# Gram of a DLRM cross kernel: two matmuls of 64 rows and 160 columns in place of one of 128 rows and 320 columns

**Trace summary.** One profiled execution on the slowest core, in us unless ns is written; L12 is line 12 of the kernel. 1 busy time (PEld: TensorE's weight loads), 2 busy tenths in 40 slices (PEclk: granted clock), 3 DMA queues, 4 the chain that ended last, 5 costly groups with the idle time before them and its releaser, 6 DMA issues. The chain is left out here.

```text
span 1332.8 us, 20391 instructions
## 1 busy us (share of the span) xinstructions
PE 1286.1 (96%) x5584; PEld 972.5 (73%) x5584; DVE 1018.5 (76%) x759; ACT 1016.3 (76%) x3666; POOL 694.3 (52%) x715
## 2 busy tenths in 40 slices
PE   4789999999999999999999999999999999999988
PEld 4467777777787777877777777877778777777777
DVE  1367887788868888688877888678887888778991
ACT  1468887788877888688877888788886888688961
POOL 7468755466546556275554656366563756421200
PEclk9899999999999999999999999999999999999999
DMA  6423331222221221222211222222222222110100
GB/s 179 144 69 74 90 91 28 60 68 69 68 67 21 56 68 61 66 68 68 66 19 52 68 68 68 67 40 47 58 68 59 68 68 68 36 32 1 55 1 1
DMA packets 161835, 80.90 MB, mean 61 GB/s; under 512 B 139706, under 2 KB 146080, under 8 KB 161504
## 3 DMA queue, kind: packets, MB, share of 16 engines
q1 hardware_dynamic: 151316, 77.15, 22.1%
q0 software_dynamic: 10288, 2.74, 2.3%
q10 hardware_dynamic: 156, 0.24, 0.1%
HBM read 71.89 MB, written 8.20 MB: 60 GB/s over the span
## 5 line engine op out<-in xcount | busy, mean ns | idle before, releaser
L461 ACT ACTIVATE scaled<-ring,x0r 128x128 f32<-128x128 f32 x3456 | 965.0, 436 | 242.7 <-PE ring L731 213.8
L609 DVE TENSOR_REDUCE x<-scaled 128x64 f32<-128x2560 f32 x256 | 719.0, 2809 | 0.1
L727 PE MATMUL ring<-W1h,x1h 128*128 128x512 f32 (+1 forms) x1280 | 618.9, 484 | 20.1 <-DVE scaled L592 13.3
L731 PE MATMUL ring<-W1h,x1l 128*128 128x512 f32 (+1 forms) x1280 | 499.6, 390 | 0.0
L728 PE MATMUL ring<-W1l,x1h 128*128 128x512 f32 (+1 forms) x1280 | 498.4, 389 | 0.0
L592 DVE TENSOR_TENSOR scaled<-ring,x0r 128x512 f32<-128x512 f32 x384 | 262.1, 688 | 254.2 <-PE ring L731 247.5
L337 POOL DMA_INDIRECT emb<-in_tables,idx x320 | 311.7, 974 | 81.5 <-issue 74.1
L727 PEld LDWEIGHTS ring<-W1h,x1h 128*128 128x128 f32 x1280 | 241.9, 189 | 120.9 <-issue 48.2
L361 POOL TENSOR_TENSOR spread<-x0r,mask 128x320 f32<-128x320 f32 x128 | 94.6, 739 | 418.3 <-PE gram_ps L740 418.3
L728 PEld LDWEIGHTS ring<-W1l,x1h 128*128 128x128 f32 x1280 | 242.7, 190 | 86.8 <-issue 49.1
L349 POOL TENSOR_TENSOR shifted<-shifted 117x512 f32<-117x512 f32 (+1 forms) x217 | 276.7, 1298 | 43.8 <-DMA shifted<-rows 42.4
(11 more groups left out here) (66 smaller groups left out, 220.4 us busy)
## 6 DMA issues: line engine op xcount, KB each, us to landing
shifted<-rows SPq DMA_DIRECT2D x64, 468.0 KB
shifted<-rows SPq DMA_DIRECT2D x32, 702.0 KB
shifted<-rows SPq DMA_DIRECT2D x93, 78.0 KB
rows<-emb SPq DMA_DIRECT2D x96, 72.0 KB
emb<-in_tables,idx POOLq DMA_INDIRECT x320, 2.4
W<-in_w SPq DMA_DIRECT2D x2, 2496.0 KB, 12.5
WT_raw<-in_wt SPq DMA_DIRECT2D x1, 768.0 KB, 4.4
rows<-emb SPq DMA_DIRECT2D x32, 18.0 KB
```

What stands on the lines that cost most here:

```text
L461: last = nc.scalar.activation(scaled[:, i % 2, pair, :, j2], ring[u % RING][:, (f - a) * CROSS:(f - a + 1) * CROSS], ACT.Copy, scale=x0r[: ...
L609: nc.vector.tensor_reduce(x2[:, i % X2_RING, cols], scaled[:, i % 2, :, cols, :].rearrange("p q m j -> p m q j"), AX.XY, ALU.add).then_inc ...
L727: nc.tensor.matmul(dst, x1h[:, g % 2, c], W1h[:, w], start=True, stop=False)
L731: nc.tensor.matmul(dst, x1l[:, g % 2, c], W1h[:, w], start=False, stop=True).then_inc(unit_made, 1)
```

**Timings so far.**

| what | before |
|---|---|
| time, median of 3 runs | 1336.4 us (1336.22 to 1338.04) |
| the profiled execution | 1334.64 us, span 1332.8 us |
| TensorE matmuls (PE) busy | 1286.1 us, 96% of the span |
| VectorE (DVE) busy | 1018.5 us, 76% |
| ScalarE (ACT) busy | 1016.3 us, 76% |
| GpSimd (POOL) busy | 694.3 us, 52% |
| idle of ScalarE before its scaling (L461), ended by TensorE | 213.8 us |
| idle of VectorE before its scaling (L592), ended by TensorE | 247.5 us |
| idle of GpSimd before the masked copy (L361), ended by the Gram (L740) | 418.3 us |
| masked copy of 128x320 on GpSimd (L361) | 128 times, 739 ns each |
| copy of the Gram on ScalarE (L473) | 128 times, 501 ns each |
| mean granted clock of TensorE | 0.993 of full speed |

**Reference program.**

```python
for W in filters:                      # W: (39*39, 128), then (128*39, 128) twice
    z = jnp.einsum('bfd,bgd->bfgd', x0, xk).reshape(b, f * g, d)
    cur = jnp.einsum('bpd,pm->bmd', z, W)
    outs.append(cur)
    xk = cur
result = jnp.concatenate(outs, axis=1)
return jnp.sum(result, axis=-1)        # the sum over the 16 numbers
...
h = jnp.concatenate([z, dense_ctx], axis=1)
h = jnp.maximum(h @ W_top1 + b_top1, 0.0)
h = jnp.maximum(h @ W_top2 + b_top2, 0.0)
y = h @ W_top3
```

**Patch.** The slot's 8 batches are taken as two halves of 4 batches (64 rows each). The mask and the masked copy are half as wide, and the Gram is two FP32 matmuls, one from rows 0 to 63 and one from rows 64 to 127, each of 160 columns, each into its own PSUM bank: one beside the third layer's sum and the transposes' results, one in the Gram's bank. One copy on ScalarE takes both banks. Because one half now shares a bank with the transposes and the third layer, both sides get waits for the copies out of it, and the places of the transposes and of three Grams move.

```diff
@@ -56,21 +56,33 @@
 HIGH_X1_AT = (2, 9)
 LOW_X1_AT = (3, 0)
 SUM_X1_AT = (3, 2)
-TURN_X0R_AT = {1: (0, 5), 2: (4, 5), 3: (8, 5), 0: (12, 5)}
-COPY_X0R_AT = {1: (0, 6), 2: (4, 6), 3: (8, 6), 0: (12, 6)}
-
-GRAM_AT = {i: ((i + 2) % SLOTS, 3) for i in range(SLOTS)} | {1: (4, 4), 2: (4, 8)}
-COPY_GRAM_AT = {i: ((i + 2) % SLOTS, 6) for i in range(SLOTS)} | {0: (4, 1), 1: (4, 6), 2: (4, 9)}
+TURN_X0R_AT = {1: (0, 8), 2: (5, 8), 3: (8, 8), 0: (12, 8)}
+COPY_X0R_AT = {1: (0, 9), 2: (5, 9), 3: (8, 9), 0: (12, 9)}
+
+GRAM_AT = {i: ((i + 2) % SLOTS, 3) for i in range(SLOTS)} | {0: (4, 1), 1: (4, 5), 2: (4, 9)}
+COPY_GRAM_AT = {i: ((i + 2) % SLOTS, 6) for i in range(SLOTS)} | {0: (4, 3), 1: (4, 7), 2: (5, 0)}
 THIRD_LAYER_FROM = (1, 8)
 COPY_S3_AT = (3, 4)
 X2_RING = 4
 SPREAD_RING = 4
+HALF_ROWS = ROWS // 2
+HALF_B = SLOT_B // 2
+GRAM_COL = 320
+GRAM_COLS = (FIELDS + 1) * HALF_B
 
 
 
 
 PAIRS = (FIELDS + 1) // 2
 EMPTY_PLACE = FIELDS
+
+
+def grams_before(place):
+    return sum(at < place for at in GRAM_AT.values()) - 2
+
+
+def turns_before(place):
+    return 1 + sum(at < place for at in TURN_X0R_AT.values())
 
 
 def unit_fields(u):
...
@@ -94,7 +106,7 @@
 
 
         eye = sb("eye", [128, 128])
-        mask = sb("mask", [128, SLOT_B])
+        mask = sb("mask", [128, HALF_B])
 
         W0 = sb("W0", [PAIR_ROWS, CHUNKS, CROSS])
         W1h = sb("W1h", [128, FIELDS * CROSS], F32R)
...
@@ -114,7 +126,7 @@
         x1l = sb("x1l", [128, 2, GROUP_COLS], F32R)
         scaled = sb("scaled", [128, 2, PAIRS, CROSS, 2])
         x2 = sb("x2", [128, X2_RING, CROSS])
-        spread = sb("spread", [128, SPREAD_RING, FIELDS + 1, SLOT_B])
+        spread = sb("spread", [128, SPREAD_RING, FIELDS + 1, HALF_B])
         gram = sb("gram", [128, FIELDS + 1, TILE_B])
         S = sb("S", [128, 3, BATCH])
...
@@ -164,8 +176,9 @@
 
         ring = [bank(f"ring{i}") for i in range(RING)]
         x1_ps = bank("x1_ps")
-        misc_ps = bank("misc_ps")
-        gram_ps = bank("gram_ps")
+        shared_ps = ctx.enter_context(nc.psum_tensor("shared_ps", [128, 2, 512], F32))
+        misc_ps, gram_ps = shared_ps[:, 0, 0:GRAM_COL], shared_ps[:, 1, :]
+        grams_ps = shared_ps[:, :, GRAM_COL:GRAM_COL + GRAM_COLS]
 
         weights_in = sem("weights_in")
         tower_in = sem("tower_in")
...
@@ -360,8 +373,8 @@
                     pool.wait_ge(gram_made, slot - SPREAD_RING + 1)
                 pool.tensor_tensor(
                     spread[:, i % SPREAD_RING, :, :],
-                    x0r[:, g % 2, j, :].unsqueeze(2).to_broadcast([128, FIELDS + 1, SLOT_B]),
-                    mask[:].unsqueeze(1).to_broadcast([128, FIELDS + 1, SLOT_B]),
+                    x0r[:, g % 2, j, :].unsqueeze(2).to_broadcast([128, FIELDS + 1, HALF_B]),
+                    mask[:].unsqueeze(1).to_broadcast([128, FIELDS + 1, HALF_B]),
                     ALU.mult).then_inc(spread_made, 1)
 
             def split_high(numbers):
...
@@ -470,9 +483,8 @@
                 if i == 0 and not (isinstance(t, int) and t == 0):
 
                     act.wait_ge(s3_copied, 2 * t)
-                nc.scalar.activation(gram[:, :, i * SLOT_B:(i + 1) * SLOT_B],
-                                     gram_ps[:, 0:(FIELDS + 1) * SLOT_B].rearrange("p (f b) -> p f b", b=SLOT_B),
-                                     ACT.Copy).then_inc(gram_copied, 1)
+                nc.scalar.activation(gram[:, :, i * SLOT_B:(i + 1) * SLOT_B].rearrange("p f (h b) -> p h f b", h=2),
+                                     grams_ps.rearrange("p h (f b) -> p h f b", b=HALF_B), ACT.Copy).then_inc(gram_copied, 1)
 
 
             act.wait_ge(w0_summed, 1)
...
@@ -691,6 +703,10 @@
                 pe.wait_ge(*group_in(t, g))
                 if not (isinstance(n, int) and n == 0):
                     pe.wait_ge(x0r_copied, n)
+                tile = t if g else t - 1
+                grams = tile * SLOTS + grams_before(TURN_X0R_AT[g])
+                if not (isinstance(grams, int) and grams <= 0):
+                    pe.wait_ge(gram_copied, grams)
                 if g == 2 and not (isinstance(t, int) and t == 0):
                     pe.wait_ge(s3_copied, 2 * t)
...
@@ -733,13 +749,23 @@
             def gram_slot(t, i):
 
                 slot = t * SLOTS + i
+                turned = (t + (i + 2 >= SLOTS)) * GROUPS + turns_before(GRAM_AT[i])
+                if i == 0 and not (isinstance(t, int) and t == 0):
+                    pe.wait_ge(s3_copied, 2 * t)
+                if not isinstance(turned, int):
+                    pe.wait_ge(x0r_copied, turned)
+                else:
+                    pe.wait_ge(x0r_copied, min(turned, TILES * GROUPS))
                 pe.wait_ge(x2_summed, 2 * (slot + 1))
                 pe.wait_ge(spread_made, slot + 1)
                 if not isinstance(slot, int) or slot > 0:
                     pe.wait_ge(gram_copied, slot)
-                nc.tensor.matmul(gram_ps[:, 0:(FIELDS + 1) * SLOT_B], x2[:, i % X2_RING, :],
-                                 spread[:, i % SPREAD_RING, :, :].rearrange("p f b -> p (f b)"),
-                                 start=True, stop=True).then_inc(gram_made, 1)
+                for h in range(2):
+                    rows = slice(HALF_ROWS * h, HALF_ROWS * h + HALF_ROWS)
+                    mm = nc.tensor.matmul(grams_ps[:, h, :], x2[rows, i % X2_RING, :],
+                                          spread[rows, i % SPREAD_RING, :, :].rearrange("p f b -> p (f b)"),
+                                          start=True, stop=True)
+                mm.then_inc(gram_made, 1)
 
             def third_layer(t, fields):
                 if fields[0] == 0:
...
@@ -901,7 +927,7 @@
         "bases": np.repeat(starts.reshape(TAKES, LANES).T, GROUP_B, axis=0),
         "tables": np.concatenate([a[f"tbl_{f}"] for f in range(FIELDS)]),
         "ident": np.eye(128, dtype=np.float32),
-        "block_mask": np.kron(np.eye(SLOT_B, dtype=np.float32), np.ones((DIM, 1), np.float32)),
+        "block_mask": np.tile(np.kron(np.eye(HALF_B, dtype=np.float32), np.ones((DIM, 1), np.float32)), (2, 1)),
         "w0a": w0[0], "w0b": w0[1],
         "w1": a["L0_rec_f1"].reshape(FIELDS, CROSS, CROSS).transpose(1, 0, 2),
         "w2": a["L0_rec_f2"].reshape(FIELDS, CROSS, CROSS).transpose(1, 0, 2),
```

**Effect.** Change in run time: +2.2%.

The kernel takes 1367.51 us after the change (1365.68 to 1368.01, 4 runs) against 1337.22 us before in the same session: a ratio of 1.0224, 95% interval 1.0207 to 1.0242, so about 30 us slower.

A forecast was written before the change was run, and what follows sets the result against it. TensorE was taken to bound the kernel. 128 Grams at 0.62 us against 0.54 (0.40 passes, 0.22 shape) add 10 us and new waits about 1 us, giving 1347 us, range 1315 to 1370 us.

The forecast's parts named there:

- TensorE bounds the kernel, and the smaller masked copy brings nothing.: Whole kernel: TensorE's matmuls are busy 96% of the span, so halving GpSimd's 739 ns masked copy gains nothing by itself.
- The new waits cost about 1 us in all, because one to five units lie between.: Waits between transposes, Grams and their copies: coming after one to five units of work, they cost about 1 us in all.
- Three passes' time, 0.40 us, since only one pair of passes overlaps.: Gram on TensorE: first half's second pass overlaps second half's first, so four 0.135 us passes take three passes' time, 0.40 us.
- The change of shape costs 0.22 us for each Gram.: TensorE around each Gram: going from 128 rows to 64 and back costs 0.22 us, estimated from four 39-row transposes.
- The sum per Gram, 0.62 us.: TensorE's order, 128 times: passes plus change of shape take 0.62 us against 0.54 before, 10 us more in all.
- The rival, a gain to 1315 us with full overlap and 0.1 us for the shape.: Gram on TensorE: halves overlap wholly, shape changes cost 0.1 us, Gram 0.37 us, kernel near 1315 us; chance of faster 0.33.

**Why the prediction was wrong in size and right in direction.**

**The main cause.** Of the 30 us that the change costs, the larger part are waits that came with sharing a PSUM bank, not the matmuls. With only the moved places and the new waits put into the kernel before, and the Gram left as one matmul of 128 rows, it took 1357.0 us, 21.6 more than before; the places alone took 2.7, so the waits cost 18.9. The two half matmuls in place of one make up the rest of the 30.3, 8.6 us, when each kernel is taken against the kernel before of its own session (10.5 us in plain times, 1357.0 to 1367.5, as the two sessions differ by 1.9). A second pair of kernels says the same: with the costliest wait made free, the kernel with two half matmuls took 1354.3 us and the one with a single Gram 1344.9, 9.4 us apart.

**TensorE bounds the kernel, and the smaller masked copy brings nothing.** Right. The masked copy fell from 739 to 454 ns and GpSimd's idle time before it rose from 418.3 to 479.7 us, all ended by the Gram.

**The new waits cost about 1 us in all, because one to five units lie between.** This step failed: together they cost 18.9 us (1357.0 us with places and waits, 1338.1 with the places alone). The prediction counted units between instructions on TensorE and didn't follow what ScalarE has to do in that time. Its copy of the Gram stands behind its scaling of unit 6. From the moment TensorE went on to unit 7, ScalarE's scaling began 0.20 us later, scaling and copy took 1.47 us, and TensorE's next column went in 0.34 us after the copy's end: 2.01 us. TensorE meanwhile had one unit and one first-layer matmul, 0.70 + 0.86 us, and then the wait: it stalled 0.45 us, about 30 times. Without the 0.20 and the 0.34 us at the two ends there would be no stall in this sum. With that wait alone taken out of the kernel with one Gram matmul, the time fell by 12.1 us to 1344.9; with the wait kept in the changed kernel and the transposes one unit later it fell to 1354.3, by 13.3 us (11.4 against the kernels before of the two sessions). So the distance is the cause. The waits at the Grams account for the other 6.8 us; by the trace about 5 of them stand at the Gram of slot 0, which moved to just after the copies of the third layer's sum and waits 0.66 us for them in seven of eight tiles. The rest was not followed.

**Three passes' time, 0.40 us, since only one pair of passes overlaps.** Wrong by one pair: the halves overlapped wholly, 0.27 us. With both halves taken from the same 64 rows a Gram took 0.94 us of TensorE's order, with different rows 0.68, and there the passes of the two halves start 7 ns apart. The Trainium skill, "TensorEngine Tiling (Array Packing)", section "Key Properties", says that different tiles can load weights and multiply in parallel; on that, the trace agrees, also for the two passes of an FP32 matmul.

**The change of shape costs 0.22 us for each Gram.** Too small: it is 0.40 us. One 64-row matmul in place of the 128-row one, same columns, no wait added, took 0.94 us against 0.54, and the kernel 40.0 us more. The estimate came from the four transposes of 39 rows, which took 0.57 us, with 0.06 to 0.09 us assumed for each. Their records start 0.06 us apart after the first, so some 0.3 us were the changes of shape there; the prediction took 0.22, near the low end of its own 0.2 to 0.3, and the Grams needed more still. The Trainium skill, "TensorEngine Tiling (Array Packing)", section "Key Properties", also says that changing the tiling mode drains the TensorE. The trace shows 0.10 us ahead of the Gram between the unit's last pass giving way and the Gram's first record, and about as much behind it. These gaps are only half of the 0.40: the other half is the weight load, which starts 0.10 us before the first column where before it ran during the pass ahead.

**The sum per Gram, 0.62 us.** Measured 0.68, since one miss took 0.13 us off and the other put 0.18 on. For 128 Grams the two stand at +18 us rather than +10. Of these only 9 to 10 reached the end. In the kernel with places and waits alone, TensorE waited 13.2 us for VectorE's scaling and 7.5 us for GpSimd's products; after the change 9.9 and 5.5. A slower Gram let the others catch up by 5.3 us; what made up the rest was not followed. So the 10 us that were forecast for the Grams came close by luck: two misses of opposite sign, and stalls that took up the remainder.

**The rival, a gain to 1315 us with full overlap and 0.1 us for the shape.** Its first half came true and its second did not: full overlap saves 0.27 us a Gram and the shape takes 0.40. So, by estimate from these readings, with every wait made free the halves would still lose about 0.14 us a Gram at this width; with the costliest made free the kernel still took 1354.3 us.

The time lay in the range, near its upper end, but the forecast of 10.6 us more was a third of the 30.3 measured, by the one term set at 1 us that measured 18.9.

**What to carry to other kernels.**

Two matmuls of 64 rows side by side save half of the columns' time, and going to 64 rows and back costs a fixed 0.40 us here: with 320 columns in FP32 (0.54 us) that is a loss. By estimate from these numbers it would need wider work, or several such matmuls in one stay, to pay; no run here shows that. When a change makes two things share a bank, price its waits by walking the other engine's order from the event that starts it (unit 6 made) to the copy, and compare that with what the waiting engine does in the same time; a count of units in between is not enough. Count the two ends as well, here 0.20 us ahead of the scaling and 0.34 us from the copy's end to the next column, as without them the sum shows no stall. If TensorE comes to the wait too early, moving the waiter by one unit may make it free: that was worth 11 to 13 us here. The wait stood ahead of unit 8 though only the transposes behind that unit needed it, so putting the wait itself behind the unit should do the same; that was not run.

**What the runs showed of the hardware.**

- Full side-by-side running of two 64-row FP32 matmuls on different rows, with separate banks: 0.68 us for the pair with its changes of shape and passes that start 7 ns apart, against 0.94 us and passes 0.135 us apart when both used the same rows.
- A fixed 0.40 us for a 64-row matmul between 128-row ones. About half are gaps ahead and behind, about half are weight loads that no longer run during the pass ahead.
- A wait of TensorE costs more than the view of waits says: in the kernel with places and waits and one Gram matmul, the 29 waits for the Gram's copy stand there with 6.2 us and, taken out, gave back 12.1.
- After a wait that really holds TensorE, time passes before it works: 0.24 us from the copy's end to the first record and 0.34 us to the first column in the stall that was read, and 0.25 us to the first record at the Gram of slot 0.
